# A walk through the branches of a loop's three bodies, made by TensorE while it waits for the routing tables

### What is the reference?

```python
# cond: x (2, 1024, 256)
h = gelu(x @ fc1_w.T + fc1_b)                       # 1024 wide
c = concat([h @ fc2_w.T + fc2_b,                    # 192 columns shared
            h @ experts_w[idx].T + experts_b[idx]]) # 64 columns by the sequence's index
# ffn: xt = c as 2048 rows
S = sigmoid(xt @ Wg); G, I = top_k(S, 2)
y[e] = gelu(xt @ W1[e] + b1[e]) @ W2[e] + b2[e]     # e = 0..7
combine = zeros(N, E); combine[n, I] += G
out = x + einsum('ne,end->nd', combine, y)
```

### What was edited?

Ahead of the tables TensorE multiplies 64 products of ones instead of 144. The loop over units stands inside a loop of two trips. In the first trip the loop over units makes three rounds on a word held in a register (24, 16, 10, so 3, 2 and 1 tiles), reaches each of the three bodies, and takes in each the other side of a new branch, which multiplies 32 products of ones. The second trip begins with what stood ahead of the loop (the wait for the tables, the reading of the count and the first word, the start of unit 0) and then runs the real units.

```diff
+    WALK = 3 * 8
 class Units:
-    def __init__(self, eng, name):
+    def __init__(self, eng, name, word=None):
         self.held = eng.alloc_register(name)
-        self.fetch(0)
+        if word is None:
+            self.fetch(0)
+        else:
+            eng.reg_mov(self.held, word)
...
-            def keep_clock(n):
+            def keep_clock(n, banks=2):
                 with pe.Fori(0, n):
-                    idle_products(8)
+                    idle_products(8, banks)
...
             pe.wait_ge(gelu_done, C * NV)
-            keep_clock(18)
+            keep_clock(8)
...
-            pe.wait_ge(table_ready, 1)
+            units_of = Units(pe, "pe_word", WALK)
+            rounds = pe.alloc_register("rounds")
+            pe.reg_mov(rounds, 3)
+
+            def start_up():
+                pe.wait_ge(table_ready, 1)
+                pe.reg_mov(rounds, unit_count(pe) - 1)
+                units_of.fetch(0)
+                first_tiles = units_of.take().tiles
+                keep_clock(4)
+                pe.wait_ge(w_ready[0], 2)
+                turn_x(NV, JW)
+                idle_products(24)
+                for c in range(BACK):
+                    open_unit(0, c, 0, first_tiles)
+                    idle_products(8, 1)
+                pe.wait_ge(y_evac, NV)
+
+            def walk_on():
+                keep_clock(4, 2)
+                pe.reg_mov(units_of.held, units_of.word * 2 // 3)
+
+            def real_unit(real, i, this, n_tiles):
+                with pe.If(real > 0):
+                    expert_unit(i, this.expert, this.next_expert, this.next_tiles, n_tiles)
+                with pe.Else():
+                    walk_on()
+
+            with pe.Fori(0, 2) as real:
+                with pe.If(real > 0):
+                    start_up()
+                with pe.Else():
+                    pe.nop()
+                with pe.Fori(0, pe.snap(rounds, min_val=3, max_val=MAXU - 1)) as i:
+                    this = units_of.take()
+                    n_tiles = this.tiles
+                    with pe.If(n_tiles > 2):
+                        real_unit(real, i, this, 3)
+                    with pe.Else():
+                        with pe.If(n_tiles > 1):
+                            real_unit(real, i, this, 2)
+                        with pe.Else():
+                            real_unit(real, i, this, 1)
+
             units = unit_count(pe)
-            units_of = Units(pe, "pe_word")
-            first_tiles = units_of.take().tiles
-            keep_clock(4)
...
-            pe.wait_ge(y_evac, NV)
-
-            with pe.Fori(0, units - 1) as i:
-                this = units_of.take()
-                n_tiles, next_tiles, e, e_next = this.tiles, this.next_tiles, this.expert, this.next_expert
-                with pe.If(n_tiles > 2):
-                    expert_unit(i, e, e_next, next_tiles, 3)
...
             last_tiles = units_of.take().tiles
```

More of the change, by code:

```diff
@@ L709, in last_unit @@
                 mm.then_inc(last_done, 1 + JW - n_tiles)
-            pe.wait_ge(table_ready, 1)
-            units = unit_count(pe)
-            units_of = Units(pe, "pe_word")
-            first_tiles = units_of.take().tiles
-            keep_clock(4)
[L716 to L721, removed]
-            pe.wait_ge(y_evac, NV)
```

### What does the profiler show before the change?

How to read it: one execution, slowest core, us unless ns; L and a number is a source line. 1 busy time by engine, 2 the same in 40 slices (tenths; PEclk the granted TensorE clock), 3 DMA queues, 4 the chain that set the end, 5 groups by cost and what they waited for, 6 DMA issues and landing times.

```text
span 433.2 us, 12454 instructions
## 1 busy us (share of the span) xinstructions
PE 370.2 (85%) x2995; PEld 360.0 (83%) x2996; DVE 236.9 (55%) x686; ACT 256.3 (59%) x580; POOL 116.8 (27%) x108
## 2 busy tenths in 40 slices
PE   7899899999977476899985889898899999999960
PEld 6799899999876475899985888897789989999950
DVE  4454865565664425666767644466545444666530
ACT  4645566666410537777887756576765556787610
POOL 2241633333352000303214032211421122204061
PEclk9999999999998958999998989999999999999995
DMA  7963052211125853616574643317531233213042
GB/s 219 392 259 119 26 173 74 75 50 44 47 98 167 229 197 106 186 19 155 149 211 82 196 72 62 55 36 218 82 59 37 27 62 62 47 15 36 0 49 25
DMA packets 33354, 45.67 MB, mean 105 GB/s; under 512 B 2762, under 2 KB 29714, under 8 KB 33170
## 3 DMA queue, kind: packets, MB, share of 16 engines
q1 hardware_dynamic: 25072, 35.28, 25.8%
q0 software_dynamic: 7584, 9.85, 14.3%
q10 hardware_dynamic: 674, 0.24, 0.5%
HBM read 31.87 MB, written 15.59 MB: 110 GB/s over the span
## 4 chain that ended last, share of the span: by engine, by line
PE 57%; issue 13%; DVE 8%; ACT 7%; ACTq 3%; DVEq 3%; DMA 3%; SPq 1%; POOL 1%; POOLq 0%
PE hps L634 18%; PE yps L642 14%; PE yps L471 11%; PE hps L460 9%; ACT g L774 5%; PE xps L480 3%; ACT hT L780 2%; DMA cbias<-in_L_cond_experts_b 2%; DVE hT L925 2%; PE rL L526 1%; DVE xT L1176 1%; DVEq L1192 1%; DMA out_rows<-ysb,yidx 1%; ACTq L235 1%; POOL out_rows L443 1%
## 5 line engine op out<-in xcount | busy, mean ns | idle before, releaser
L634 PE MATMUL hps<-xT,w1s 128*128 (+1 forms) x816 | 139.4, 307 | 34.0 <-ACT g L774 12.4
L925 DVE TENSOR_TENSOR hT<-g,hT 128x256 fp32r<-128x256 f32 (+1 forms) x200 | 91.7, 462 | 112.4 <-ACT hT L780 110.5
L634 PEld LDWEIGHTS hps<-xT,w1s 128*128 128x128 f32 x816 | 118.7, 195 | 39.9 <-issue 37.3
L774 ACT ACTIVATE g<-hps,biasT 128x256 f32<-128x256 f32 (+1 forms) x200 | 99.2, 496 | 77.5 <-PE hps L634 37.8
L642 PE MATMUL yps<-w2s,hT 128*128 (+1 forms) x888 | 130.2, 286 | 1.7 <-DVE rows L1140 1.0
L428 POOL DMA_INDIRECT out_rows<-ysb,yidx x39 | 62.0, 1589 | 221.3 <-DVE yidx L1170 214.3
L642 PEld LDWEIGHTS yps<-w2s,hT 128*128 128x128 f32 x888 | 118.5, 193 | 2.5 <-issue 1.5
L780 ACT ACTIVATE hT<-g 128x256 fp32r<-128x256 f32 (+1 forms) x200 | 87.7, 439 | 27.5 <-PE yps L471 23.2
L471 PE MATMUL yps<-fc2T,hT 128*128 (+1 forms) x384 | 56.8, 289 | 1.4 <-DVE rows L948 1.3
L460 PE MATMUL hps<-xT,fc1T 128*128 128x256 f32 x384 | 55.1, 282 | 0.4 <-ACT g L774 0.4
L471 PEld LDWEIGHTS yps<-fc2T,hT 128*128 128x128 f32 x384 | 49.9, 188 | 2.0 <-issue 2.0
(11 more groups left out here) (133 smaller groups left out, 215.3 us busy)
## 6 DMA issues: line engine op xcount, KB each, us to landing
raw<-in_L_ffn_W SPq DMA_DIRECT2D x16, 1024.0 KB, 6.9
xu<-expert_rows SPq DMA_DIRECT2D x17, 397.5 KB, 3.3
expert_rows<-fill SPq DMA_DIRECT2D x8, 397.5 KB, 5.3
xu<-in_x SPq DMA_DIRECT2D x8, 256.0 KB, 2.8
raw<-in_L_cond_fc_w SPq DMA_DIRECT2D x3, 512.0 KB, 5.8
b2bc<-in_L_ffn_b SPq DMA_DIRECT2D x1, 1024.0 KB, 11.9
out_rows<-ysb,yidx POOLq DMA_INDIRECT x39
raw<-in_L_cond_fc_w SPq DMA_DIRECT2D x2, 256.0 KB, 7.3
```

The source lines that it names most:

```text
L634: mm = nc.tensor.matmul(hps[:, c % 2, 0:n_rows], w1s[:, a, k, c * P:(c + 1) * P], xT[:, bass.ds(v % 2, 1), b, k, 0:n_rows], start=(n == 0) ...
L774: nc.scalar.activation(g[:, c, 0:n_rows], hps[:, c % 2, 0:n_rows], func, bias=bias).then_inc(gelu_done, 1)
L925: nc.vector.tensor_tensor(hT[:, 1, c, 0:n_rows], g[:, c, 0:n_rows], hT[:, 0, c, 0:n_rows].bitcast(F32), ALU.subtract).then_inc(hsplit_done, 1)
```

### How long did it take before?

| what | before |
|---|---|
| median time | 436.71 us |
| the profiled execution: time, and span in the trace | 435.04 us, 433.2 us |
| TensorE busy | 370.2 us (85%) |
| ScalarE busy | 256.3 us (59%) |
| VectorE busy | 236.9 us (55%) |
| the chain that ended last: TensorE, "issue" | 57%, 13% |
| instruction queues q8 and q14, whole span | 12 packets (0.20 MB) and 12 packets (0.10 MB) |
| the 144 products of ones ahead of the tables (line 585) | 125.07 to 133.27 us |

### What was expected?

The prediction took TensorE (busy 85% of the span) to bound the kernel, its end following from when the loop over units gets going: 436.7 - 9.45 - 1.5 + 6 + 0.5 = 432.3, given as 432.5 us, range 427 to 437.

### Did it help?

Slower: a run takes 4.7% more time than it did.

The changed kernel takes 459.01 us (median of 4 runs, 457.69 to 459.12) against 437.59 us for the kernel before beside it: a ratio of 1.0474, 95% interval 1.0424 to 1.0524. It is slower by some 21 us. The profiled execution has a span of 457.1 us against 433.2, 23.9 us more.

What follows compares the result with a forecast made beforehand.

Steps and rivals of the forecast that it cites:

- the stops in the first units: TensorE's three stops in units 0 and 1 (5.51, 2.50, 1.44 us), read as instruction loading; removing them saves 9.45 us.
- the 1.44 us on entering the two-tile body: TensorE's stop on entering the two-tile body in the first two units, read as instruction loading, 1.44 of 9.45 us.
- the cost of the walk's stops: Walk ahead of unit 0: about four first jumps at an estimated 2 us, 8 us, of which 6 us delay the start.
- the 1.5 us that I let hide: Start of unit 0: about 1.5 us of the walk's 8 us hides, since the first rows land only at 139.15 us.
- the strongest way to a slower kernel: Five walk stops of 2.5 us (12.5 us, 10 after the tables), 3 us loading again in the bodies: 440 us; slower: chance 0.12.
- its products cost 0.9 us more than the ones they replace: Ahead of unit 0: 64 + 96 = 160 idle products against 144, about 0.9 us more.
- the full clock in unit 0: After the stops in unit 0 the clock is 0.57 for 6.2 us; a running engine would save perhaps 1.5 us more.
- one branch per unit: The extra branch in every unit adds perhaps 0.5 us in all.

### Why was the prediction wrong?

The main cause of the measured outcome: the walk itself takes about 24 us longer than the wait that it was to fill. TensorE stood still for 4.31, 7.90 and 8.02 us before the three rounds, 20.2 us together, while code came in (9 packets on TensorE's instruction queue, 7 of them in the stops), and the first unit's rows were transposed at 164.55 us in place of 139.44. With the walk's code kept in the program but the walk not made, and 144 products of ones ahead of the tables as before, the kernel took 441.85 us; with the walk, 459.01 us. With the walk made twice, the three rounds stopped for 19.80 us the first time, and for 2.44 us the second, when nothing was loaded.

Point by point:

- That the stops in the first units come from code met for the first time: right for the one-tile body. The walk took its 5.51 and 2.50 us away, and unit 0 got 8.8 us shorter.
- That the 1.44 us on entering the two-tile body was of the same kind: wrong. After a walk that visits that body TensorE waits there 1.76 us, by the trace for ScalarE, and 1.76 us after a walk that only visits the one-tile body. The trace of the kernel before could have told: it has no packet on the instruction queue between 160.03 and 187.69 us, around this wait at 173 us, and it has the same wait again on a later entry into that body, put down to ScalarE:

```profile
242.09 0.98 PE L634 MATMUL hps<-xT,w1s 128*128 x6 [1.44 <-ACT g L774]
```

That no later unit showed such a stop was thus misread, and a wait marked as "issue" is no proof of loading.

- The step that failed is the cost of the walk's stops. I counted four jumps at an estimated 2 us, 8 us, of which 6 would delay the start (with the 1.5 us that I let hide it would be 6.5). The walk's rounds had stops of 20.2 us, with 1.08 us more ahead of the start-up, and the start was 24.2 us later against the end of the routing. The price of one loading was about right: 20.2 us over 9 packets is 2.2 us each. The number was not: the same stretch of the kernel before has 4 packets, and the same program without the walk has 12 in all against 16 with it. Nor does every loading stop TensorE: of the five packets that the kernel before brings in from its start-up to 190 us, three (at 144.68, 160.03 and 187.69 us) came while TensorE was at work, and its first entry into the three-tile body, at 188.33 us, has no stop. There was one body's loading to win, 8.0 us, and the walk stood still for three. What I called the strongest way to a slower kernel, 12.5 us of stops, was still too short.
- That its products cost 0.9 us more than the ones they replace: too little. This took the full clock for granted. In the three rounds the granted clock was 0.62, 0.52 and 0.50, and the 96 products took 3.1, 3.6 and 3.6 us. They don't overlap much of the loading either: without them the stops ran together into one of 22.72 us, and the kernel still took 452.34 us.
- That the full clock in unit 0 would give 1.5 us on top of the loading: the stretch gave back 8.8 us in all, and 8.0 of that are the two stops themselves. The slow products before come mostly after unit 1's rows are transposed, and there the full clock gave nothing: from that transposition to the first product on those rows it is 11.03 us now, with three waits for ScalarE (0.45, 0.45 and 1.06 us), and was 10.59 us.
- That one branch per unit costs 0.5 us in all: too little. A two-tile unit took 13.77 us where it took 13.48 us, and with the branches kept but no walk 13.79 us; a three-tile unit took some 17.5 us in each. The later units lost 4.4 us together, 1.3 of it in one one-tile unit (20.13 us against 18.79) that lost nothing with the walk made twice (18.74). And it isn't the branch alone: with the walk's products left out, the same branch stood in every unit and a two-tile unit took 13.59 us.
- Not foreseen: the next two units lost 3.1 us. In part the branches do that, as units 1 and 2 are longer without the walk too; with it about 1 us more is lost, and the chain of waits of the changed kernel then runs over the filling of the regions and the loading of the third expert's weights, which both start only after unit 0's rows are transposed. ScalarE waits 0.59 us for these weights there, and TensorE for ScalarE; how much of the 1 us this is, no run shows.

The Trainium skill, page "Runtime: NRT & Kernel Launch", section "Instruction fetch mechanics", says that code comes in blocks of 16 KiB over a DMA queue of the engine's own, and that a taken branch to a block not at hand has to wait for it. The traces agree: 0.26 MB in 16 packets are 16.3 KB each, and packets of that queue lie in the stops. The section gives TensorE's instruction memory as 128 KiB, which is eight blocks, and in a remark speaks of two. The runs differ from the remark, and the measurement decides: a walk that loaded 9 packets was repeated without loading one, and the changed kernel then ran all three bodies from 162 to 420 us without a packet.

What stays open is why walking loads 4 packets more than running does. The code doesn't need them: with all three rounds led through the one-tile body 5 packets came in, and the loop then ran to its end without another. Loading the same piece twice, or pieces beyond a branch that are then not used, would both do it; no run here tells them apart.

### What carries over to other kernels?

Warming up code moves its loading, and it is free only if the wait that it fills is longer than the loading: here that wait had about 10 us from the last routing product to the tables, and the walk needed 30 us (129.7 to 160.1 us) to gain 8.8. Ask first which loading is paid for as it stands: what comes while the engine has work, as three of five packets did here, shows no stop, and a walk can turn it into one. Then count the packets of the instruction queue in a stretch like that and multiply by what one costs (2.2 to 3.2 us here), not the branches in the source; as the walk brought in 9 where the kernel before had 4, this count is a lower bound. And the branches and the code of the warming stay when it is over: kept without the walk they cost 6.0 us at the median, more than half of the 8.8 us that the walk gained in unit 0.

### What did the runs show of the hardware?

- Loading code was slow with the DMA engines nearly empty as well: one stop of 8.02 us at a DMA share of 0.04, and, with the walk's products left out, one of 22.72 us with 7 packets, 3.2 us each, at a share of 0.15 in its last 17.5 us.
- Code once loaded stayed. From 162 to 420 us the changed kernel ran through three bodies in changing order with no packet on TensorE's instruction queue; a repeated walk had none either.
- Going straight to code that lies far on was no short way: to reach the third body alone, past two others, TensorE stood still for 12.17 us with 4 packets, more than for any single round of the walk that went body by body (4.31, 7.90 and 8.02 us).
- Matrix products of ones don't keep the clock up when the engine stops between them: after stops of 7.90 and 8.02 us it was granted 0.52 and 0.50 of full speed, near its lower level of 1.2 GHz, over all of the next 32 products; after one of 4.31 us the first 12 products had 1.00 and those behind them 0.51.
